# Rotary attention of a four-layer float32 model: loop over sequences written out, a row of probabilities scaled ahead of the next maximum, and the projections of the next sequence begun inside this one

**Profile.** How to read it: one execution, slowest core, us unless ns; L and a number is a source line. 1 busy time by engine, 2 the same in 40 slices (tenths; PEclk the granted TensorE clock), 3 DMA queues, 4 the chain that set the end, 5 groups by cost and what they waited for, 6 DMA issues and landing times. The chain is left out here.

```text
span 5773.9 us, 98069 instructions
## 1 busy us (share of the span) xinstructions
PE 4272.9 (74%) x39193; PEld 2769.3 (48%) x39193; DVE 3154.0 (55%) x4751; ACT 2743.9 (48%) x4218; POOL 1970.4 (34%) x1513
## 2 busy tenths in 40 slices
PE   6897798799689668886665866766666665287668
PEld 3785597488389523334643722322222223165443
DVE  6446644744744357773222257777877775252442
ACT  5223422522422236564324478888878885162112
POOL 3332332432333142200405345555555553450000
PEclk9888888888888779997867987878878886587878
DMA  3000000000000122220111212121212122021000
GB/s 126 2 2 1 1 2 2 1 2 2 0 2 2 50 68 75 73 70 18 46 50 50 76 57 44 23 44 23 44 22 44 22 44 44 30 67 46 0 0 15
DMA packets 154488, 186.56 MB, mean 32 GB/s; under 512 B 79904, under 2 KB 120488, under 8 KB 150600
## 3 DMA queue, kind: packets, MB, share of 16 engines
q1 hardware_dynamic: 142440, 158.13, 10.7%
q0 software_dynamic: 11616, 22.39, 1.2%
HBM read 99.25 MB, written 83.04 MB: 32 GB/s over the span
## 5 line engine op out<-in xcount | busy, mean ns | idle before, releaser
L2172 ACT ACTIVATE strain_soft<-strain_soft,strain_pos 128x1024 f32<-128x1024 f32 x1024 | 1089.2, 1139 | 146.6 <-DVE strain_soft L1990 146.4
L1990 POOL TENSOR_TENSOR strain_soft<-strain_feats 128x1024 f32<-128x1024 f32 x384 | 827.5, 2163 | 651.6 <-PE strain_p_l L2110 637.6
L2110 PE MATMUL strain_p_l<-strain_soft,par_L 128*32 128x512 f32 x4096 | 639.0, 716 | 478.4 <-DVE strain_raw L2203 252.4
L1990 DVE TENSOR_TENSOR strain_soft<-strain_feats,strain_p_f 128x1024 f32<-128x1024 f32 x640 | 753.0, 1213 | 203.7 <-PE strain_p_l L2110 200.8
L2727 ACT ACTIVATE delta_ysb<-delta_ps 128x256 f32<-128x256 f32 (+1 forms) x384 | 146.9, 383 | 709.0 <-PE delta_ps L2514 617.8
L2110 PEld LDWEIGHTS strain_p_l<-strain_soft,par_L 128*32 128x32 f32 x4096 | 96.3, 119 | 794.1 <-ACT strain_soft L2172 399.8
L1433 ACT ACTIVATE heads_probs<-heads_p 128x512 f32<-128x512 f32 (+3 forms) x768 | 335.4, 489 | 297.2 <-PE heads_p L1331 248.8
L2449 POOL TENSOR_TENSOR delta_vT<-delta_vT,par_L0a 128x256 f32<-128x256 f32 x384 | 278.9, 741 | 485.7 <-DVE delta_tt L2808 219.9
L1472 DVE TENSOR_REDUCE heads_tops<-heads_p 128x2 f32<-128x1024 f32 (+3 forms) x384 | 351.4, 953 | 116.1 <-PE heads_p L1354 80.3
L2832 DVE SCALAR_TENSOR_TENSOR delta_acc<-delta_raw,par_L0a,delta_acc 128x1024 f32<-128x1024 f32 x216 | 366.9, 1721 | 26.0 <-ACT delta_acc L2675 20.8
L2425 POOL TENSOR_TENSOR delta_square<-delta_qkT 128x512 f32<-128x512 f32 x128 | 194.9, 1543 | 305.1 <-ACT delta_qkT L2663 305.1
(11 more groups left out here) (533 smaller groups left out, 8876.6 us busy)
## 6 DMA issues: line engine op xcount, KB each, us to landing
strain_band<-bands SPq DMA_DIRECT2D x16, 2048.0 KB, 7.7
heads_ring<-image SPq DMA_DIRECT2D x64, 256.0 KB, 3.9
bands<-strain_weight SPq DMA_DIRECT2D x32, 512.0 KB, 11.2
exp_got<-sent SPq DMA_DIRECT2D x97, 132.0 KB, 2.2
image<-heads_parts SPq DMA_DIRECT2D x48, 256.0 KB, 2.7
sent<-fill SPq DMA_DIRECT2D x26, 396.0 KB, 4.3
results<-heads_taken SPq DMA_DIRECT2D x32, 256.0 KB, 2.0
exp_home<-back SPq DMA_DIRECT2D x16, 512.0 KB, 3.8
```

The costliest lines, as they stand in the source:

```text
L1990: neng.tensor_tensor(soft[:, o % FOLD, :], feats[:, group % 2, order(o) + 1:order(o) + 1 + T], of, ALU.subtract).then_inc(sem, 1)
L2110: last = nc.tensor.matmul(p_l[quarter, m % 2, :], core.w("L2a_out")[:, at:at + 32], soft[:, 2 * pair + par, half * BLK:(half + 1) * BLK], ...
L2172: nc.scalar.activation(soft[:, o % FOLD, :], soft[:, o % FOLD, :], ACT.Gelu, bias=pos[:, order(o):order(o) + 1]).then_inc(gelu_s, 1)
```

**Starting point.**

- time, median of 3 (lowest to highest): 5776.76 us (5764.89 to 5786.56)
- profiled execution, its time / its span: 5775.72 us / 5773.9 us
- TensorE busy (weight loads apart): 4272.9 us, 74%
- VectorE / ScalarE / GpSimd busy: 3154.0 us, 55% / 2743.9 us, 48% / 1970.4 us, 34%
- mean granted TensorE clock: 0.818 of full speed
- `rotary_attention` in the span: from 5314.7 us on, four sequences

**Task.**

```python
def rope_rotate(x):
    T, C = (x.shape[-2], x.shape[-1])
    inv_freq = 1.0 / THETA ** (jnp.arange(0, C, 2, dtype=jnp.float32) / C)
    freqs = jnp.arange(T, dtype=jnp.float32)[:, None] * inv_freq[None, :]
    freqs = jnp.repeat(freqs, 2, axis=-1)
    cos, sin = (jnp.cos(freqs), jnp.sin(freqs))
    xp = x.reshape(x.shape[:-1] + (C // 2, 2))
    x_rot = jnp.stack((-xp[..., 1], xp[..., 0]), axis=-1).reshape(x.shape)
    return x * cos + x_rot * sin
B, T, C = x.shape                       # 4, 1024, 128, float32
Q = rope_rotate(x @ Wq + bq)
K = rope_rotate(x @ Wk + bk)
V = x @ Wv + bv
A = jnp.einsum('btc,bsc->bts', Q, K) / jnp.sqrt(jnp.float32(C))
causal = jnp.tril(jnp.ones((T, T), dtype=bool))
A = jnp.where(causal, A, -jnp.inf)
P = jax.nn.softmax(A, axis=-1)
out = jnp.einsum('bts,bsc->btc', P, V)
return out @ Wo + bo
...
xn = _layernorm(x, axis=-1)
x = x + _L3_attn_ref(xn, ...) + _L3_ffn_ref(xn, ...)
```

**Patch.** The loop over sequences is written out, with semaphores that count from zero. VectorE now takes the maximum of block j, copies the transposes of j-1, and scales block j as soon as its exponential is there, before the maximum of j+1. The first half of the projections of the next sequence goes between the last transposes and the last two products with the values; the values stand between the two halves of the projections, and the output projection of the second half stands behind the values of the next sequence. The input copy for the next sequence moves up to block 1. Work and shapes are the same. The diff, whole:

```diff
--- before.py
+++ after.py
@@ -1775,13 +1775,16 @@
         p_o, p_y = st.ps("p_o", [P, BLK]), st.ps("p_y", [P, BLK])
         p_four = p_s[:, :, :].rearrange("p a (h t) -> p (a h) t", h=2)
         (x_s, proj_s, chain_s, rotated_s, turn_s, moved_s, score_s, top_s, ntop_s, exp_s, inv_s, norm_s, pv_s,
-         out_t_s, y_s, out_s) = (st.sem(n) for n in (
+         out_t_s, y_s, out_s, table_s) = (st.sem(n, ahead=False) for n in (
              "x", "proj", "chain", "rotated", "turn", "moved", "score", "top", "ntop", "exp", "inv", "norm",
-             "pv", "out_t", "y", "out"))
-        table_s = st.sem("table", ahead=False)
+             "pv", "out_t", "y", "out", "table"))
         block = st.block()
         groups = [(j, g) for j in range(QT) for g in range(1 if j < 4 else 2)]
-        first_group = {j: 2 + groups.index((j, 0)) for j in range(QT)}
+        first_group = [2 + groups.index((j, 0)) for j in range(QT)] + [turns]
+
+        def reach(eng, sem, count):
+            if count > 0:
+                eng.wait_ge(sem, count)
 
         @block.gpsimd
         def _(pool):
@@ -1791,138 +1794,174 @@
         @block.tensor
         def _(pe):
             pe.wait_ge(core.arrived["L3"], 16)
-            done = AHEAD
+
+            def project(b, u):
+                if u == 0:
+                    pe.wait_ge(x_s, b + 1)
+                    reach(pe, exp_s, b * QT)
+                else:
+                    pe.wait_ge(rotated_s, b * 4 + 2)
+                for n, name in enumerate(("L3_Wq", "L3_Wqs", "L3_Wk", "L3_Wks")):
+                    last = nc.tensor.matmul(p_four[:, n, :], core.w(name), x[:, u * BLK:(u + 1) * BLK], start=True, stop=True)
+                last.then_inc(proj_s, 1)
+
+            def values(b, u):
+                reach(pe, moved_s, b * turns + u - 1)
+                for t in range(4):
+                    tile = u * 4 + t
+                    last = nc.tensor.matmul(p_t[:, u, t * P:(t + 1) * P], x[:, tile * P:(tile + 1) * P], core.w("L3_Wv"),
+                                            start=True, stop=True)
+                last.then_inc(turn_s, 1)
+
+            def scores(b, j):
+                wide = (j + 1) * P
+                reach(pe, exp_s, b * QT + j - 1)
+                for a in range(0, wide, BLK):
+                    z = min(wide, a + BLK)
+                    nc.tensor.matmul(p_s[:, j % 2, a:z], q[:, j * P:(j + 1) * P], k[:, a:z], start=True, stop=(z < wide))
+                nc.tensor.matmul(p_s[:, j % 2, j * P:wide], core.w("ident"), core.w("mask_wide"), start=False,
+                                 stop=True).then_inc(score_s, 1)
 
             def transposes(b, j):
-                pe.wait_ge(norm_s, b * QT + (done + j + 1))
+                pe.wait_ge(norm_s, b * QT + j + 1)
                 for g in range(1 if j < 4 else 2):
                     n = first_group[j] + g
-                    pe.wait_ge(moved_s, b * turns + (done + n - 1))
+                    pe.wait_ge(moved_s, b * turns + n - 1)
                     for t in range(4 * g, min(4 * g + 4, j + 1)):
                         last = nc.tensor.transpose(p_t[:, n % 2, (t % 4) * P:(t % 4 + 1) * P],
                                                    probs[:, j % 2, t * P:(t + 1) * P], core.w("ident"))
                     last.then_inc(turn_s, 1)
 
             def weigh(b, j):
-                pe.wait_ge(moved_s, b * turns + (done + first_group[j] + (1 if j < 4 else 2)))
-                pe.wait_ge(out_t_s, b * QT + (done + j))
+                pe.wait_ge(moved_s, b * turns + first_group[j + 1])
+                reach(pe, out_t_s, b * QT + j)
                 for t in range(j + 1):
                     last = nc.tensor.matmul(p_o[:, 0:P], value[:, t, :], probs_t[:, j % 2, t * P:(t + 1) * P],
                                             start=(t == 0), stop=(t == j))
                 last.then_inc(pv_s, 1)
 
-            with pe.Fori(0, NB) as b:
-                pe.wait_ge(x_s, b + (done + 1))
-                pe.wait_ge(exp_s, b * QT + done)
+            def joined(b, u):
+                pe.wait_ge(out_t_s, (b + 1) * QT)
+                reach(pe, out_s, b * 2 + u)
+                nc.tensor.matmul(p_y[:, :], core.w("L3_Wo"), out_t[:, u * BLK:(u + 1) * BLK], start=True, stop=True).then_inc(y_s, 1)
+
+            project(0, 0)
+            for b in range(NB):
                 for u in range(2):
-                    pe.wait_ge(rotated_s, b * 4 + (done + 2 * u))
-                    for n, name in enumerate(("L3_Wq", "L3_Wqs", "L3_Wk", "L3_Wks")):
-                        last = nc.tensor.matmul(p_four[:, n, :], core.w(name), x[:, u * BLK:(u + 1) * BLK], start=True,
-                                                stop=True)
-                    last.then_inc(proj_s, 1)
-                for u in range(2):
-                    pe.wait_ge(moved_s, b * turns + (done + u))
-                    for t in range(4):
-                        tile = u * 4 + t
-                        last = nc.tensor.matmul(p_t[:, u, t * P:(t + 1) * P], x[:, tile * P:(tile + 1) * P],
-                                                core.w("L3_Wv"), start=True, stop=True)
-                    last.then_inc(turn_s, 1)
-                pe.wait_ge(rotated_s, b * 4 + (done + 4))
+                    values(b, u)
+                if b > 0:
+                    joined(b - 1, 1)
+                project(b, 1)
+                pe.wait_ge(rotated_s, b * 4 + 4)
+                for j in range(QT + 2):
+                    if j < QT:
+                        scores(b, j)
+                    if 1 <= j <= QT:
+                        transposes(b, j - 1)
+                    if j == QT and b + 1 < NB:
+                        project(b + 1, 0)
+                    if j >= 2:
+                        weigh(b, j - 2)
+                joined(b, 0)
+            joined(NB - 1, 1)
+
+        @block.scalar
+        def _(act):
+            def inputs(b):
+                reach(act, proj_s, b * 2)
+                reach(act, turn_s, (b - 1) * turns + 2 if b > 0 else 0)
+                nc.scalar.activation(x[:, :], core.normed[:, b * PADT + 4:b * PADT + 4 + T], ACT.Copy).then_inc(x_s, 1)
+
+            act.wait_ge(core.arrived["L3"], 16)
+            inputs(0)
+            for b in range(NB):
                 for j in range(QT + 2):
                     if j < QT:
                         wide = (j + 1) * P
-                        pe.wait_ge(exp_s, b * QT + (done + j - 1))
-                        for a in range(0, wide, BLK):
-                            z = min(wide, a + BLK)
-                            nc.tensor.matmul(p_s[:, j % 2, a:z], q[:, j * P:(j + 1) * P], k[:, a:z], start=True,
-                                             stop=(z < wide))
-                        nc.tensor.matmul(p_s[:, j % 2, j * P:wide], core.w("ident"), core.w("mask_wide"), start=False,
-                                         stop=True).then_inc(score_s, 1)
-                    if 1 <= j <= QT:
-                        transposes(b, j - 1)
-                    if j >= 2:
-                        weigh(b, j - 2)
-                for u in range(2):
-                    pe.wait_ge(out_t_s, b * QT + (done + QT))
-                    pe.wait_ge(out_s, b * 2 + (done + u))
-                    nc.tensor.matmul(p_y[:, :], core.w("L3_Wo"), out_t[:, u * BLK:(u + 1) * BLK], start=True,
-                                     stop=True).then_inc(y_s, 1)
-
-        @block.scalar
-        def _(act):
-            done = AHEAD
-            with act.Fori(0, NB) as b:
-                act.wait_ge(moved_s, b * turns + done)
-                act.wait_ge(core.arrived["L3"], 16)
-                nc.scalar.activation(x[:, :], core.normed[:, bass.ds(b * PADT + 4, T)], ACT.Copy).then_inc(x_s, 1)
-                for j in range(QT + 2):
-                    if j < QT:
-                        wide = (j + 1) * P
-                        act.wait_ge(turn_s, b * turns + (done + (first_group[j - 1] if j >= 2 else 0)))
-                        act.wait_ge(ntop_s, b * QT + (done + j + 1))
+                        reach(act, turn_s, b * turns + (first_group[j - 1] if j >= 2 else 0))
+                        act.wait_ge(ntop_s, b * QT + j + 1)
                         nc.scalar.activation(probs[:, j % 2, 0:wide], p_s[:, j % 2, 0:wide], ACT.Exp, scale=scale,
                                              bias=ntop[:, j:j + 1], accum_out=total[:, j:j + 1]).then_inc(exp_s, 1)
                     if j >= 2:
                         i = j - 2
-                        act.wait_ge(y_s, b * 2 + done)
-                        act.wait_ge(pv_s, b * QT + (done + i + 1))
+                        reach(act, y_s, b * 2)
+                        act.wait_ge(pv_s, b * QT + i + 1)
                         nc.scalar.activation(out_t[:, i * P:(i + 1) * P], p_o[:, 0:P], ACT.Copy).then_inc(out_t_s, 1)
+                    if j == 1 and b + 1 < NB:
+                        inputs(b + 1)
 
         @block.vector
         def _(dve):
```

(101 more changed lines are left out.)

**Predicted.** It took the attention stage, about 272 us, as bound by a loop between TensorE and VectorE, with 89.4 us of TensorE waits on the path. Gains of 36, 14 and 6 us, less 4, gave 52 us: 5725 us, between 5696 and 5752.

**After the run.** The edit saved 1.6% of the run time.

The kernel takes 5686.68 us (median of 4, 5671.77 to 5691.48) where the kernel before takes 5776.20 us (median of 4): ratio 0.9841, 95% interval 0.9814 to 0.9868, so 90 us less (76 to 107 by that interval). The profiled execution took 5690.01 us, its span is 5688.2 us.

A forecast was written before the change was run, and what follows sets the result against it.

The forecast's parts named there:

- Scaling ahead of the next maximum: Attention blocks: transposes find their row ready in wide blocks; 4 of 13.1 us a sequence stay, about 36 us gained.
- The boundary between two sequences: Between sequences: first rotation hides behind two products, the wait for the values goes; about 14 us gained.
- early copies and output projections: Input copies and output projections placed earlier in the attention stage: some 6 us more gained.
- The second rotation: At each sequence boundary: stays bare, 4.7 us each time, 19 us.
- The granted clock: Whole attention stage, busy near 80%: a fuller TensorE may be granted less, so 4 us off the gain.
- The strongest way to slower: Whole attention stage: granted clock falls to half, 327 us against 272 us, kernel 5832 us; chance of slower 0.03.

**Why the direction was right and the size wrong.**

- **The main cause of the 90 us.** The attention stage fell from 275.1 to 185.5 us. Of these 89.6 us, 60.8 are idle time of TensorE that went (99.75 to 38.97 us), 28.8 are busy time: the same matmuls took 146.5 us instead of 175.3, as the mean granted clock of the stage rose from 0.84 to 0.92. The new order of VectorE in the attention blocks does most of it: with the loop over sequences written out and this order alone, the boundary left as it was, the kernel was 79 us faster than before (ratio 0.9863, 0.9825 to 0.9902, that is 57 to 101 us), and its stage took 213.9 us. The loop written out alone gave nothing that the whole time shows (ratio 0.9989, 0.9974 to 1.0005); its stage took 265.8 us in one profile.
- **Scaling ahead of the next maximum: right in mechanism and size, not in where the rest lies.** The prediction kept 4 of 13.1 us of waits a sequence, all in the narrow blocks, and counted 36 us gained. The wait ahead of the transposes fell from 52.5 to 12.0 us, that is 40.5 us. Of the waits for the scaling that stayed, 11.6 us, the narrow blocks have 4.6 and the last and widest block 7.0, 1.7 to 1.8 us in each sequence: TensorE has no further scores to make while it is scaled.
- **The boundary between two sequences: right, with a little luck.** The prediction counted 14 us, and 6 us for early copies and output projections. The idle time outside the wait ahead of the transposes fell by 60.8 - 40.5 = 20.3 us. Some 3 us of them also went with the loop written out alone (47.2 us outside that wait before, 44.3 then), which the prediction had at nothing. The second rotation was to stay uncovered at 4.7 us each; it did, at 17.6 / 4 = 4.4 us.
- **The granted clock: wrong, and this is the step that failed.** The prediction took 4 us off the gain, since a fuller TensorE might be granted less, and got 56 - 4 = 52 us, 5725 us. Measured, the term was 28.8 us with the other sign. With 56 + 29 = 85 us in its place the sum would be 5692 us, against 5686.7 measured. The term came from two stretches of different stages, 0.85 at 64% busy and 0.70 at 95%. They differ in more than load, and why the second had the lower clock is not shown; inside the attention stage the relation ran the other way.
- **What the trace of before already showed.** Cut into stretches of 6 us, it had the clock at 0.50 in blocks behind the rotation in the second and third sequences, for 12 us in the third, and at 1.00 in the last products of each. The mean over 100 us hid both.
- **That the waits held the clock down, and not the old order by itself, is shown** by the kernel before with matmuls added in its waits and nothing else changed: the clock of the stage rose to 0.95, its own matmuls took 142.6 instead of 175.3 us, and the kernel was 33 us faster (ratio 0.9942, 0.9923 to 0.9962) although it did more work. The Trainium skill says in "TensorE: Matmul & The Clock Gate" (section Part 1: The HAM clock gate) that the array's default state is the throttled one and that activity releases it. By that rule these runs agree, 0.84 with the waits and 0.95 with them filled.
- **Which waits.** With matmuls filled in at the waits in the attention blocks alone, the 128x512 score matmuls fell from 709 to 593 ns and the stage by 16.4 us. Filled in at the boundary alone, the scores took 770 ns in the profile and the stage fell by 5.8 us. With the loop written out and the new boundary, but the old order on VectorE, TensorE was idle 18 us less than with the loop written out alone; the busy time was 176.8 us, no lower than before, and the kernel only 13 us faster (ratio 0.9977, 0.9959 to 0.9995). The new order on VectorE, which makes this the kernel after, then took the busy time from 176.8 to 146.5 us. I read this as the waits of 1.2 to 2.5 us ahead of the transposes, one in almost every block, keeping the clock from coming back after the longer gap of the rotation. The Trainium skill tells in "TensorE: Matmul & The Clock Gate" (section A second HAM failure mode: psum-queue depth-cycling) of short idle times between groups of matmuls that made the clock swing in another kernel. By that rule the trace agrees: score matmuls of 709 ns before, 593 ns with those waits gone or filled.
- **The strongest way to slower did not come.** It was a clock at half over the whole stage, 327 us for it. The mean of the stage was 0.92, and 1.00 in the wide blocks.
- **What stays open.** What the new boundary adds once the row is scaled ahead. In single profiles the stage fell from 213.9 to 185.5 us (idle 58.1 to 39.0, busy 155.8 to 146.5); the whole times, ratios 0.9863 (0.9825 to 0.9902) without and 0.9841 (0.9814 to 0.9868) with it, can't be told apart; in the two profiles the stage behind took 167.4 and 178.7 us. Then, why the clock was lower, not higher, in the blocks with the new boundary and the old order on VectorE: it was at 0.50 for 12 us behind the rotation in all four sequences of that profile, so it is more than a chance of one sequence, but no run separates the reason. There the first block follows the rotation directly; before, the values stand between. And with the boundary filled alone the whole time gained 22 us (ratio 0.9962, 0.9941 to 0.9983), more than the 5.8 us of its stage; only one execution was profiled.

**What to carry to other kernels.**

Where two engines take turns, put a step whose input is ready, and for which the other engine waits, ahead of a step that must itself wait for that engine. Here it was the scaling of one row ahead of the maximum of the next; with the loop written out it was worth 79 us (57 to 101) of the 90. Price a removed wait of TensorE twice: its own length, and the matmuls behind it that ran at the lower clock, read in stretches of a few microseconds of that same stage; here 60.8 and 28.8 us. Do not take the clock of one stage from another.

**What the runs showed of the hardware.**

- Matmuls nobody needs can make a kernel faster: 96 of them, 68.6 us of TensorE time, took 22.8 us off their stage in the profile and 33 us off the whole (ratio 0.9942, 0.9923 to 0.9962).
- With waits of 1.2 to 2.5 us, one in almost every block, the clock stayed at its lower level for 12 us behind a rotation in one of the four sequences of the kernel before, and in all four with the new boundary and the old order on VectorE. With the waits filled or gone it was, in the blocks, at 1.00 from the third stretch of 6 us at the latest.
- The part of the kernel that no run touched moved by up to 27 us ahead of the stage and 20 us behind it between profiles. A change of this size in one stage is better read from that stage's own busy and idle time than from one whole time.
